# The opening slot of a feed-forward kernel, computed for two token tiles at a time

### What does this kernel compute?

```python
x = x + 0.5 * ffn(layernorm(x))
x = x + attn(layernorm(x))
x = x + 0.5 * ffn(layernorm(x))

def ffn(x):                                  # 512 -> 512
    g, u = x @ sw1.T, x @ sw2.T              # 2048 hidden units, shared by all rows
    shared_out = silu(g) * u @ sw3.T
    scores = sigmoid(x @ router_w.T)         # 8 experts, the best two of each row
    ...
    return shared_out + routed_out           # routed: 256 hidden units per expert
```

### What was edited?

Slot 0 computes gate and up for tiles 0 and 1 first, with half-width products (128 by 256), and then for tiles 2 and 3. The gate's half of the first weights is split on ScalarE between tiles 1 and 2 and on VectorE one place later, behind the last shift; the up half follows behind tile 3. Before slot 0 VectorE does the statistics of the next tile ahead of the shift of the one before. The first weight load moves from ScalarE's queue, where it waited for the first tile's rows, to SyncE's queue behind the four row loads. The third parts and the logits of the first five tiles move to later positions.

```diff
-            SPLITS += [(2 * w - 2, kind, w) for kind in (("gu",) if w else ("g", "u"))] + [(2 * w - 1, "down", w)]
+            SPLITS += [(2 * w - 2, "gu", w)] if w else [(-3, "g", 0), (-2, "u", 0)]
+            SPLITS += [(2 * w - 1, "down", w)]
...
-        CONST_SLOT = 1
+        CONST_SLOT, FIRST_SPLIT = 1, -5
...
-                turned = ((1, 3), (2, 0), (2, 4), (3, 1))[n]
-                logits_at = ((1, 5), (2, 2), (2, 5), (3, 2))[n]
+                turned = ((1, 5), (2, 2), (2, 5), (3, 2))[n]
+                logits_at = ((2, 1), (2, 4), (3, 1), (3, 4))[n]
             elif n == 4:
-                turned, logits_at = (3, 3), (3, 5)
+                turned, logits_at = (3, 5), (4, 1)
...
             def _(e):
                 for n in range(4):
                     Prep(n).sp_load(e)
+                load_raw(e, 0)
...
+                def pair_products(ps, gu, pair):
+                    cols = slice(2 * pair * P, (2 * pair + 2) * P)
+                    i = 0
+                    for c in range(NDC):
+                        for wp, xp in PASSES:
+                            at = gu * NDC * HC + c * HC
+                            m = e.matmul(ps[:, cols], wb[:, 0, wp, at:at + P], XT_READ[0][:, xp, c, cols],
+                                         start=(i == 0), stop=(i == 3 * NDC - 1))
+                            i += 1
+                    return m
+
+                def first_products():
+                    e.wait_ge(S("w_low").sem, split_done("g", 0))
+                    for tt in range(2):
+                        crossed(e, tt)
+                    pair_products(psG, 0, 0)
+                    e.wait_ge(S("w_low").sem, split_done("u", 0))
+                    pair_products(psU, 1, 0)
+                    for tt in range(2, TI):
+                        crossed(e, tt)
+                    pair_products(psG, 0, 1).then_inc(S("h_g").sem, 1)
+                    pair_products(psU, 1, 1).then_inc(S("h_u").sem, 1)
...
+                    if s == 0:
+                        first_products()
+                        return
...
-                e.wait_ge(S("x_loaded0").sem, 16)
-                load_raw(e, 0)
-
...
-                    for kind, n in splits_at(s)[:1]:
+                    for kind, n in ([("g", 0)] if s == FIRST_SPLIT else splits_at(s)[:s != -3]):
                         act_split(e, kind, n)
...
                     for p in preps(s, NORMED):
-                        if TILE[p.n][STATS] < s:
+                        if TILE[p.n][STATS] < s and s >= 0:
                             p.vec_norm(e)
...
                     for p in preps(s, STATS):
                         p.vec_stats(e, o)
                     for p in preps(s, NORMED):
-                        if TILE[p.n][STATS] == s:
+                        if TILE[p.n][STATS] == s or s < 0:
                             p.vec_norm(e)
+                    if s == -3:
+                        vec_split(e, "g", 0)
+                    for p in preps(s - 1, HIGH):
+                        if p.n < 4:
+                            p.vec_low(e)
...
-                    for p in preps(s - 1, HIGH):
-                        if p.n < 4:
-                            p.vec_low(e)
...
-                    for kind, n in splits_at(s)[:1]:
+                    for kind, n in splits_at(s)[:s != -3]:
                         vec_split(e, kind, n)
```

More of the change, by code:

```diff
@@ L1544, in slot @@
                         if s < UNIT:
-                            e.wait_ge(S("w_low").sem, split_done("gu" if s else "g", chunk(s)))
+                            e.wait_ge(S("w_low").sem, split_done("gu", chunk(s)))
                         elif s % UNIT >= 2 * KT:
@@ L1550, in slot @@
                         e.wait_ge(S("r_mul").sem, NB * (ROUTED_AT.index(s) + 1) - 1)
-                    elif s:
+                    else:
                         e.wait_ge(S("h_silu").sem, s)
@@ L1556, in slot @@
                     sides(s, 1)
[L1557 to L1560, removed]
+                    e.wait_ge(S("h_mul").sem, s)
                     products(psU, s, 1, "h_u", 2)
                     sides(s, 3)
-                    behind = s > 0 and s not in ROUTED_AT
+                    behind = s not in ROUTED_AT
                     if behind:
```

### What did one profiled run look like?

The page is one execution under the profiler, slowest core; times in us unless marked ns, Lnnn a source line. Parts: engine busy times, 40 slices in busy tenths (PEclk is TensorE's granted clock), DMA queues, the critical chain, the costliest instruction groups (busy, mean ns, idle before and its releaser), DMA issues.

```text
span 1477.3 us, 21867 instructions
## 1 busy us (share of the span) xinstructions
PE 1411.3 (96%) x7494; PEld 680.5 (46%) x7642; DVE 944.7 (64%) x1295; ACT 553.3 (37%) x1153; POOL 499.0 (34%) x424
## 2 busy tenths in 40 slices
PE   4999999999999999999999999999999999999998
PEld 2444444444444544445454444444444444444443
DVE  5778853333448889888889888979925633333233
ACT  4666323333223433445435454444233213333211
POOL 2321132221245464352625443543412132221353
PEclk9999999999999999999999999999999999999999
DMA  9999658887592566176426552445338268888595
GB/s 307 305 350 313 265 153 209 193 193 175 190 285 95 169 204 197 48 224 157 129 72 185 157 157 72 135 153 134 107 100 245 69 181 211 196 188 189 182 309 180
DMA packets 233724, 272.63 MB, mean 185 GB/s; under 512 B 132242, under 2 KB 156818, under 8 KB 230162
## 3 DMA queue, kind: packets, MB, share of 16 engines
q1 hardware_dynamic: 198594, 166.34, 39.4%
q10 hardware_dynamic: 23664, 67.66, 14.5%
q0 software_dynamic: 11360, 37.23, 9.4%
HBM read 168.39 MB, written 72.88 MB: 163 GB/s over the span
## 4 chain that ended last, share of the span: by engine, by line
PE 61%; DVE 12%; issue 7%; DMA 5%; POOL 2%; ACT 2%; SPq 0%; POOLq 0%; ACTq 0%; DVEq 0%
PE bank L1477 23%; PE bank L1600 13%; PE bank L1491 12%; PE bank L1625 7%; DVE region L1146 3%; DMA rows<-x2p 2%; DMA rows<-sorted_y,slots 2%; PE side L1119 1%; PE side L1613 1%; DVE region L1152 1%; DVE rows L686 1%; POOL rows L665 1%; DVE sgh L1846 1%; DVE rows L689 1%; PE side L1252 1%
## 5 line engine op out<-in xcount | busy, mean ns | idle before, releaser
L1477 PE MATMUL bank<-xT,wb 128*128 128x512 bf16 x2609 | 606.1, 381 | 28.6 <-DMA xT<-region 17.7
L1477 PEld LDWEIGHTS bank<-xT,wb 128*128 128x128 bf16 x2688 | 257.0, 98 | 324.3 <-issue 30.9
L1805 POOL TENSOR_TENSOR hs<-sgh,hs 128x512 bf16<-128x512 f32 x126 | 158.1, 1255 | 638.2 <-ACT hs L1697 637.9
L1491 PE MATMUL bank<-wb,hs 128*128 128x512 bf16 x1509 | 355.9, 381 | 1.7 <-issue 0.2
L1491 PEld LDWEIGHTS bank<-wb,hs 128*128 128x128 bf16 x1536 | 148.8, 98 | 174.4 <-issue 1.4
L1600 PE MATMUL bank<-wr,region 128*128 x889 | 217.2, 379 | 1.2
L1697 ACT ACTIVATE hs<-sgh 128x512 bf16<-128x512 f32 x128 | 80.9, 632 | 360.4 <-DVE sgh L1846 360.4
L1846 DVE TENSOR_TENSOR sgh<-bank,sgh 128x512 f32<-128x512 f32 x128 | 88.0, 687 | 158.0 <-PE bank L1477 157.2
L1146 DVE TENSOR_TENSOR region<-region 128x1024 f32<-128x1024 f32 x128 | 181.7, 1443 | 0.9
L1794 POOL DMA_INDIRECT region<-xnd,idxs x78 | 74.3, 953 | 221.4 <-DMA region<-region 212.9
L1152 DVE TENSOR_REDUCE region<-region 128x256 f32<-128x2048 f32 x64 | 146.3, 2286 | 2.2
(11 more groups left out here) (182 smaller groups left out, 1354.5 us busy)
## 6 DMA issues: line engine op xcount, KB each, us to landing
wb<-wsplit ACTq DMA_DIRECT2D x42, 1024.0 KB, 5.9
wb<-wsplit ACTq DMA_DIRECT2D x42, 512.0 KB, 4.3
sorted_y<-region SPq DMA_DIRECT2D x78, 256.0 KB
wsplit<-wb SPq DMA_DIRECT2D x8, 1536.0 KB, 7.7
wr<-wall SPq DMA_DIRECT2D x6, 1536.0 KB, 9.6
rows<-x SPq DMA_DIRECT2D x32, 256.0 KB, 5.5
region<-xln SPq DMA_DIRECT2D x128, 64.0 KB, 3.3
xnd<-rows SPq DMA_DIRECT2D x30, 256.0 KB, 4.8
```

The source lines that it names most:

```text
L1477: m = e.matmul(ps[:], wb[:, w % 2, wp, at:at + P], xt[:, xp, c, :], start=(i == 0), stop=(i == 3 * NDC - 1))
L1491: m = e.matmul(psD[tt][:], hs[:, s % 2, hp, tt * P:(tt + 1) * P], wb[:, w % 2, wp, at:at + D], start=(first and i == 0), stop=(last and i ...
L1805: e.tensor_tensor(hs[:, s % 2, 1, :], sgh[:, s % 2, :], hs[:, s % 2, 0, :], ALU.subtract).then_inc(S("h_lo").sem, 1)
```

### What were the times without the change?

| | |
|---|---|
| median of 3 runs | 1479.25 us |
| the profiled execution, its span | 1479.01 us, 1477.3 us |
| TensorE busy | 1411.3 us, 96% of the span |
| VectorE busy | 944.7 us, 64% |
| ScalarE busy | 553.3 us, 37% |
| GpSimd busy | 499.0 us, 34% |
| TensorE's idle time ahead of its first product | 17.7 us |

### Did it help?

The kernel needs nearly the same time, 0.23% less.

In runs taken together the changed kernel takes 1478.58 us (median of 22 runs, 1472.33 to 1481.87) and the kernel before 1482.28 us (median of 22, 1477.87 to 1486.81). The ratio is 0.9977 with a 95% interval of 0.9968 to 0.9987: faster by 3.4 us (1.9 to 4.7), worked out on 1482.28. The forecast was 1473.2 from 1479.25, a ratio of 0.9959.

A forecast was written before the change was run, and what follows sets the result against it. The prediction took TensorE as 96% busy behind the opening. From 1479.25 us, 3.7 + 2.1 + 2.1 = 7.9 us could go, less about 2, so about 6 us: 1473.2 us, range 1470.0 to 1477.5.

The forecast's parts named there:

- starting TensorE on two tiles: Opening: TensorE starts once tiles 0 and 1 landed and their weights are split; slot 0 ends 3.7 us earlier, near 21.3.
- a wait for VectorE's third part: Later side pieces put the down products ahead of TensorE's wait for VectorE's third part; 2.1 us can go.
- a wait for ScalarE's copy: Later side pieces spread TensorE's wait for ScalarE's copy; 2.1 us can go.
- less 2 us: About 2 us off: VectorE's work from 24.98 us is unchanged, almost gapless; fifth tile's rows arrive no earlier than queues allow.
- What is won stays won: Behind the opening TensorE is 96% busy, so the opening's gain of about 6 us lasts to the end.
- The danger: Opening, 10 to 20 us: DMA engines full, tiles land late as before; about 1480 us; chance within 0.3%: 0.30.

### Why was the forecast right in its direction and wrong in its size?

The forecast was 6 us faster: 3.7 us from starting TensorE on two tiles, 2.1 us from a wait for VectorE's third part, 2.1 us from a wait for ScalarE's copy, less 2 us. Measured were 3.4 us (ratio 0.9977, interval 0.9968 to 0.9987). The kernel before itself took 1482.28 us in these runs, 3.0 us more than in the three that the forecast started from, so its size is judged by the ratio.

**The main cause of the measured gain is the later place of the side pieces (the third parts and the logits of the first five tiles), not the half-width start.** With slot 0 at full width again and everything else changed, the kernel took 1477.03 us against 1479.73, a ratio of 0.9974 (0.9957 to 0.9991), as much as the whole change within the intervals; its trace leads the kernel before by 3.6 us from slot 9 to slot 20. (The lead is how much earlier VectorE's multiplication of a slot starts.) With the pieces at their old places and the half-width start kept, it took 1478.83 us, a ratio of 0.9997 (0.9986 to 1.0009): no gain that the runs can show. The pieces gain because the down products of slot 0, which need nothing of them, now run while VectorE makes the third part; at full width the wait of 2.1 us there is gone, and TensorE's following slots, and with them VectorE's multiplications, come earlier. The later places were not tried alone: the kernel at full width keeps the new order of VectorE's work and the earlier weights too, which bring slot 0 forward by 0.68 us.

Point by point:

- *The early start itself was sized well.* The first product came at 13.64 us (forecast 13.9) and slot 0's multiplication at 21.63 us (forecast 21.3). In part that is luck, as two misses cancelled: tile 1's low part was ready at 9.91 us, not 10.5, and TensorE started 3.7 us behind it, not 3.4. The Trainium skill ("TensorE: Matmul & The Clock Gate", Part 1) says that the length of the slow phase at the start of a burst varies from run to run; the trace agrees, since the same 48 half-width products took 7.87 us in one execution of the changed kernel and 8.26 us in another.
- *The step that failed is the addition of the 3.7 us to the two waits, with 2 us taken off.* They are not independent terms. In the changed kernel slot 0's multiplication came 3.35 us earlier, the wait for the third part shrank by 1.6 us (2.1 to 0.5) and the wait for ScalarE's copy grew by 1.3 us (2.1 to 3.4): 3.7 us, of which the trace shows 3.1 us at slot 6. At full width the same three are 0.68, 2.1 and 0.7 us: 3.5 us, and the trace shows 3.45. So of the 2.7 us by which the half-width start brings slot 0 further forward 2.5 come back as longer waits, 0.5 us for the third part and 2.0 us for ScalarE's copy. Behind slot 0 VectorE has 8.3 us of work that does not shrink (33.25 - 24.98 in the kernel before), and its first part needs tile 4's rows.
- *The half-width start alone loses its lead to a wait and to the clock.* With the pieces at their old places slot 0 led by 4.56 us. VectorE then waited 2.60 us for tile 4's rows, and TensorE 3.96 us instead of 2.1 for the third part, which took 1.86 us; behind this wait the granted clock fell to half and the 12 down products took 4.44 us instead of 2.75, which took 1.69 us. About 1 us was left. The 2 us taken off in the forecast are near the first of the two; the forecast has no term for the second.
- *The term of 2.1 us for ScalarE's copy had the wrong sign.* The wait grew from 2.1 to 3.4 us, at three places; in a second execution it was 3.0 us. At the longest of them (1.68 us) ScalarE's copy stands behind work that waits for VectorE, and VectorE waited 3.07 us for tile 6's rows: issued 2.4 us earlier than in the kernel before, they landed 11.1 us after their issue instead of 7.0, so 1.7 us later. At full width these rows held nobody up, and the wait for ScalarE's copy was 1.4 us.
- *"What is won stays won" failed as well.* At slot 6 the changed kernel led by 3.07 us, at slot 9 by 0.80 us; in a second execution by 3.61 and 1.73 us. The lead goes at waits for transposing transfers, and in the first execution at the clock: the transfer of tile 7 took 8.9 us instead of 7.2 to land, the wait for it was 0.64 us longer than in the kernel before, and the 18 products behind it ran for the most part at half clock and took 1.7 us longer than the same 18 a slot later (5.73 for 4.04). With the experts' weights loaded two slots later, so that 1.5 MB less stood ahead in the queues, tile 6's rows landed in 5.9 us and the lead was 6.05 us at slot 6. That is the size forecast for the end, but only in the opening of a kernel with a lighter queue; that kernel lost it again where its later splits met the routing, at waits of 3.1 and 3.8 us with a fall of the clock behind each (a lag of 3.34 us at slot 20).
- *The danger was named, for the wrong transfers.* The forecast saw the DMA engines full and feared for the first four tiles. Those came in time: tile 1's low part began at 9.23 us and released TensorE 4.4 us later, with the first weights in the same queue. It is the tiles of the next image, behind the later weights, that paid. The Trainium skill ("DMA: Bandwidth & Descriptors", Issuing engines are not separate DMA queues) says that transfers of all issuing engines run on the same 16 DMA engines and interleave. No run here tests the move of the first weights from ScalarE's queue to SyncE's by itself; with it, the first product came 4.0 us earlier.

What stays open: whether the half-width start is worth exactly nothing or up to some 2 us either way, as the ratios of 0.9977 and 0.9974 have intervals of that width; what happens behind slot 20, where the two profiled executions of the changed kernel lead by 0.9 and 1.8 us and the medians say 3.4 us (1.9 to 4.7); and why the clock falls behind one wait and not behind another.

### What carries over to other kernels?

Two waits on one chain are not two gains: when TensorE is fed by a VectorE that has hardly a gap, an earlier start makes the next wait longer (2.1 us became 3.96) and can cost clock behind it (1.7 us), and what helps is to put independent products ahead of the piece that waits. Follow a lead slot by slot, with the start of one recurring instruction in both traces, before adding it to the end: here 3.1 us at slot 6 were 0.8 us at slot 9. Where the queues of transfers are full, an earlier consumer meets its data at the old time, so look for the next tile's landing time as well as for the first one's.

### What did the runs show of the hardware that had not been expected?

- A wait of TensorE can cost more than its length. Behind 2.03 us of waiting for tile 7's transfer, with the granted clock at 1.00 before, the clock fell to half (1.2 GHz of 2.4); from 80 to 83 us the mean granted clock was 0.53, and the 18 products behind the wait took 5.73 us, where 18 of them took 4.04 us a slot later. It fell too behind waits of 3.96 us (half-width start with the pieces at their old places) and of 3.1 and 3.8 us (experts' weights later). Behind 1.76 us in a second execution, and behind 2.12 us in the kernel before, it stayed at 1.00. The windows of the first execution and of the second:

```profile
80.00:83.00 3.00, 3.00 (x10) 0.53 0.93 352
```

```profile
79.00:82.00 3.00, 2.95 (x14) 1.00 1.01 395
```

- The landing time of a transfer of 256 KB of rows went from 5.9 to 11.1 us, between two kernels that differ in 1.5 MB of weights standing ahead of it. With these weights ahead, issuing it earlier hardly brought it earlier: issued at 29.5 to 32.6 us in seven traces, it arrived at 38.8 to 41.3 us.
